# Expert blocks: who scales the second half of the results, VectorE or ScalarE

## What was changed

The two scaled results from `upb[1]` of a block are made by ScalarE, as those from `upb[0]` already were, and VectorE makes none. ScalarE's `take_results` takes bank 0 and then bank 1, at the same place in its order, ahead of `z_high`. Buffers, semaphores and the work of the other engines stay.

```diff
--- before.py
+++ after.py
@@ -2109,10 +2109,11 @@
                 if b >= YB:
                     before = b - YB
                     act.wait_ge(scattered[before % YB], 16 * SLOTS * (before // YB + 1))
-                act.wait_ge(up_ready, 2 * b + 1)
-                for t in range(2):
-                    nc.scalar.activation(y[b % YB][:, t, :], upb[0][:, t * E:(t + 1) * E], ACT.Copy,
-                                         scale=rows[b % XB][:, t, 257:258]).then_inc(y_ready[0], 1)
+                for j in range(2):
+                    act.wait_ge(up_ready, 2 * b + j + 1)
+                    for t in range(2):
+                        nc.scalar.activation(y[b % YB][:, 2 * j + t, :], upb[j][:, t * E:(t + 1) * E], ACT.Copy,
+                                             scale=rows[b % XB][:, 2 * j + t, 257:258]).then_inc(y_ready[j], 1)
 
             e = of_block(0)
             take_weights(0, e)
@@ -2153,23 +2154,12 @@
                 wait(dve, up_ready, 2 * (b - 1))
                 nc.vector.tensor_tensor(z_low[p][:], z[p][:], z_top[p][:], ALU.subtract).then_inc(z_low_ready, 1)
 
-            def take_results(b):
-                if b >= YB:
-                    before = b - YB
-                    dve.wait_ge(scattered[before % YB], 16 * SLOTS * (before // YB + 1))
-                dve.wait_ge(up_ready, 2 * b + 2)
-                for t in range(2):
-                    nc.vector.tensor_scalar(y[b % YB][:, 2 + t, :], upb[1][:, t * E:(t + 1) * E],
-                                            rows[b % XB][:, 2 + t, 257:258], None, ALU.mult).then_inc(y_ready[1], 1)
-
             split_x(0)
             for b in range(BLOCKS + 1):
                 if b + 1 < BLOCKS:
                     split_x(b + 1)
                 if b < BLOCKS:
                     split_z(b)
-                if b > 0:
-                    take_results(b - 1)
 
 
 def combine(nc, ctx, sems, sb_const, kept, mixed, gamma, beta, out):
```

## What the kernel has to compute

```python
z = _gelu(jnp.einsum('bsh,ehd->bsed', x, down_w) + down_b)
expert_out = jnp.einsum('bsed,edh->bseh', z, up_w)
moe_out = jnp.einsum('bseh,bse->bsh', expert_out, sparse)
return _layer_norm(x + moe_out, gamma, beta)
```

## Where the time went without the edit

| | |
|---|---|
| time, median of three runs | 3127.43 us (3116.17 to 3129.9) |
| profiled execution, own time | 3116.56 us |
| its span in the profile | 3114.8 us |
| mean granted clock of TensorE | 0.937 |
| expert blocks, first to last transposes | 2400.0 to 2865.5 us |
| PE, DVE, ACT, POOL busy over the span | 84%, 69%, 59%, 53% |

### Its profile

The page is one execution under the profiler, slowest core; times in us unless marked ns, Lnnn a source line. Parts: engine busy times, 40 slices in busy tenths (PEclk is TensorE's granted clock), DMA queues, the critical chain, the costliest instruction groups (busy, mean ns, idle before and its releaser), DMA issues. The chain is left out here.

```text
span 3114.8 us, 65487 instructions
## 1 busy us (share of the span) xinstructions
PE 2620.1 (84%) x22360; PEld 1866.6 (60%) x22360; DVE 2140.0 (69%) x4857; ACT 1823.3 (59%) x3739; POOL 1646.3 (53%) x2251
## 2 busy tenths in 40 slices
PE   3999589999999999999999999999841999999243
PEld 3988556655665656565555565565431888888121
DVE  2555467776777676767677777777554888888486
ACT  3565245656565656565565665655432777777475
POOL 0000245546675757666667676665534566666254
PEclk9999789999999999999999999999955999999666
DMA  7664376665665666674656656655355455554896
GB/s 152 178 175 109 57 74 77 79 74 87 87 95 78 98 79 97 83 98 75 96 82 94 89 88 88 93 83 74 59 138 137 140 151 157 150 158 122 226 288 186
DMA packets 397815, 354.38 MB, mean 114 GB/s; under 512 B 87172, under 2 KB 365912, under 8 KB 393912
## 3 DMA queue, kind: packets, MB, share of 16 engines
q1 hardware_dynamic: 366808, 281.66, 53.2%
q0 software_dynamic: 29568, 59.00, 6.0%
q10 hardware_dynamic: 1120, 9.63, 1.1%
HBM read 166.98 MB, written 101.82 MB: 86 GB/s over the span
## 5 line engine op out<-in xcount | busy, mean ns | idle before, releaser
L1378 DVE TENSOR_REDUCE a_mx<-a_sm 128x2 f32<-128x546 f32 x768 | 556.1, 724 | 314.7 <-PE a_sm L951 284.8
L1030 ACT ACTIVATE a_p<-a_st 128x546 f32<-128x546 f32 x768 | 476.7, 621 | 210.5 <-PE a_st L948 195.8
L948 PE MATMUL a_sm<-a_kst,a_qst 96*128 96x273 bf16 x1536 | 362.8, 288 | 92.1 <-DVE a_mx L1378 84.2
L2023 POOL DMA_INDIRECT results_scratch<-x_y,x_rows x304 | 293.5, 965 | 203.1 <-ACT x_y L2114 132.0
L948 PE MATMUL a_st<-a_qst,a_kst 98*128 98x273 bf16 x1536 | 313.4, 286 | 19.6 <-ACT a_p L1030 15.5
L951 PE MATMUL a_sm<-neg_diag,ident_bf 128*128 128x128 bf16 x1536 | 309.7, 222 | 0.0
L754 POOL TENSOR_SCALAR_AFFINE_SELECT a_p<-a_p 128x508 f32<-128x508 f32 (+1 forms) x384 | 248.5, 672 | 113.1 <-ACT a_p L1030 112.0
L788 POOL DMA_INDIRECT sorted_scratch<-g_x,g_slot_of x264 | 261.9, 992 | 73.4 <-issue 67.6
L948 PEld LDWEIGHTS a_sm<-a_kst,a_qst 96*128 96x128 bf16 x1536 | 151.2, 98 | 234.9 <-DVE a_mx L1378 174.5
L832 POOL TENSOR_TENSOR a_parts<-a_qkr,a_parts 96x1092 bf16<-96x1092 f32 x64 | 144.7, 2261 | 259.2 <-DVE a_parts L1173 259.1
L207 PE MATMUL t_prod<-t_w,t_pixT 128*128 128x191 f32 x1176 | 214.7, 332 | 27.0 <-ACT t_pixT L303 12.0
(11 more groups left out here) (309 smaller groups left out, 6572.1 us busy)
## 6 DMA issues: line engine op xcount, KB each, us to landing
a_qst<-a_parts SPq DMA_DIRECT2D x384, 102.4 KB
a_kst<-a_parts SPq DMA_DIRECT2D x384, 102.4 KB
t_pix<-x SPq DMA_DIRECT2D x42, 896.0 KB, 19.0
x_rows<-sorted_scratch SPq DMA_DIRECT2D x76, 384.0 KB, 3.6
f_r<-results_scratch SPq DMA_DIRECT2D x78, 336.0 KB, 7.8
f_h<-mixed_scratch SPq DMA_DIRECT2D x39, 336.0 KB, 5.8
out<-f_y SPq DMA_DIRECT2D x39, 336.0 KB, 4.1
mixed_scratch<-a_hr SPq DMA_DIRECT2D x64, 192.0 KB
```

The costliest lines, as they stand in the source:

```text
L948: last = pe.matmul(bank[:, t, 0:NT], left[0:rows, h, TILES[t]], right[0:rows, h, 0:NT], start=True, stop=not mask)
L1030: nc.scalar.activation(prob[h // HG][:, h % HG], st[:, :, 0:NT], ACT.Exp).then_inc(exp_done, 1)
L1378: nc.vector.tensor_reduce(mx[:, :, h], sm[:, :, 0:NT], AX.X, ALU.max).then_inc(max_done, 1)
L2023: nc.gpsimd.indirect_dma_start(out=kept["results"][:, :], out_offset=bass.IndirectOffsetOnAxis(ap=rows[b % XB][:, t, 256:257].bitcast(I32) ...
```

## Timing with the edit

New time over old: 0.9897, so faster.

| | before | after |
|---|---|---|
| median of four runs | 3128.66 us (3116.17 to 3131.27) | 3094.59 us (3088.27 to 3098.94) |
| profiled execution, own time | 3116.56 us | 3088.27 us |
| its span | 3114.8 us | 3086.5 us |
| mean granted clock | 0.937 | 0.937 |
| transposes of the expert blocks, first start to last group's start | 2400.0 to 2865.5, 465.5 us | 2396.9 to 2835.8, 438.9 us |

The changed kernel takes 0.9897 of the time before, 95% interval 0.9866 to 0.9929: 1.03% less, 34 us by the medians. The two profiled executions differ by 28.3 us, and 465.5 - 438.9 = 26.6 us of that lie in the expert blocks. The medians differ by 6 us more; single executions of one kernel spread by 10 to 18 us, which can cover that.

What follows compares the result with a forecast made beforehand. The prediction took a VectorE-ScalarE loop to bound the expert blocks before and TensorE after: 0.20 us of wait times 76 blocks is 15 us, 3127.4 - 15 is 3112, stated as 3113 us, 8 in 10 between 3101 and 3126.

Steps and rivals of the forecast that it cites:

- a loop through ScalarE and VectorE set 6.22 us: Expert blocks: x_st copies, gelu, z_top, z_low, two results and next x_top follow each other, setting 6.22 us per block.
- the loop would shrink to about 5.56 us: Expert blocks: taking VectorE's two results out shortens the loop by 0.66 us to about 5.56 us, below TensorE's 6.01.
- TensorE would be the new limit: Expert blocks: with the loop at about 5.56 us and ScalarE at about 5.6, TensorE's 6.01 us per block limits.
- its need was 6.01 us, and the gain "its wait and no more: 12.8 / 63 = 0.20 us": Expert blocks: TensorE needs 6.01 us per block; only its 0.20 us wait before the transposes is gained, 15 us over 76.
- ScalarE could carry four results, and z_high would still be in time: Expert blocks: ScalarE rises from 4.88 to about 5.6 us; z_high, about 0.7 us later after gelu, keeps some 3 us.
- Gelu moved earlier: Expert blocks, ScalarE: gelu itself moves earlier, while z_high comes about 0.7 us later after it; no size given for gelu.
- the clock might be granted less to a TensorE without pauses: Expert blocks: at clock 0.95, 6.01 us become 6.33 and the kernel takes about 3135 us; chance of slower 0.06.

## Afterwards

### Why the prediction was right in mechanism and wrong in size

The main cause: before, a ring over VectorE and ScalarE set the pace of the 76 expert blocks at 6.22 us. It runs from VectorE's mask of x (x_top) over ScalarE's copies (x_st) and gelu to VectorE's mask and subtraction of z (z_top, z_low), its two results, and the next mask of x. The change took 0.66 us of VectorE's work out of it, and the block fell to TensorE's own 5.85 us; 76 x 0.37 = 28 us, of which 26.6 us are seen in the expert blocks of the two profiles, out of 28.3 us in their spans and 34 us in the medians. The forecast was 3113 us, 15 us of gain; 3094.59 us were measured, below the lower bound of 3101.

- **That a loop through ScalarE and VectorE set 6.22 us: right, and shown.** With the two results kept on VectorE but put ahead of the split of z, where VectorE had waited 0.93 us, the kernel took 3099.5 us against 3127.4, and most blocks 5.85 us. With a useless VectorE operation of 0.69 us put into the loop of the changed kernel, it took 3123.3 us and a block 6.18.
- **That the loop would shrink to about 5.56 us: right.** With one of TensorE's five down products left out the changed kernel ran at 5.57 us a block, with ScalarE again waiting for x_top.
- **That TensorE would be the new limit: right.** It shows no pause in the steady blocks, and the block got shorter as soon as it had less to do.
- **That its need was 6.01 us, and the gain "its wait and no more: 12.8 / 63 = 0.20 us": this step failed.** The need is 5.85 us and the pause was worth 0.37. Both numbers came from the bars of the trace. From the start of the last two up products to the start of the transposes there were 0.60 us before and 0.22 after, so the pause cost 0.38 us, while its idle time was shown as 0.21: the rest lay under the bar of the matmul ahead of it, which reaches 0.17 us past the moment at which the next could start. For the same reason busy time of 6.01 us counts one such overhang in every block that pauses: 5.85 + 0.17 = 6.02. 0.37 x 76 in place of 0.20 x 76 is 28 us in place of 15, and 3127.4 - 28 = 3099 us would have been 5 us from the measured 3094.6 us.
- **That ScalarE could carry four results, and z_high would still be in time: right.** The two more are drawn 0.73 us long (0.74 had been taken), but take 0.62 us from start to the next operation's start, and ScalarE's busy time rose from 4.88 to 5.42 us a block where about 5.6 had been forecast. z_high ends at 2702.32 and the up products that need it start at 2703.64. Gelu moved earlier, as forecast: it begins 2.10 us ahead of the transposes, where it was 0.50 us before. ScalarE's new wait for the second bank is 0.44 us a block and holds nobody up.
- **That the clock might be granted less to a TensorE without pauses: it was not.** It is 1.00 in the same stretch, 2470 to 2530 us, before and after.

What stays open is the 6 us between the 28 us of the profiles and the 34 us of the medians. It is within the spread of single executions, and the code of no stage outside the expert blocks was changed; in the profiles of all six kernels of this case these blocks began anywhere from 2396.9 to 2411.8 us, though everything ahead of them is the same.

### What to carry to other kernels

Measure what a pause of TensorE costs by starts: the distance from the last matmul ahead of it to the first behind it, less the same distance where nothing waits. The idle time alone was 0.21 us of 0.38 here, and with half a mask more on VectorE, which made each block 0.06 us longer, no pause was shown at all. The weight loads' wait is only a hint: it was 0.34 us for the 0.38, but with the two results moved ahead in VectorE's order it was 0.16 us where nothing was lost. Where no engine but TensorE is near full and it pauses once per block, follow the chain round until it comes back to its own line: an operation in that ring can be moved to another engine or to a place in the same engine's order where it already waits. Here the second gave nearly as much (3099.5 against 3094.6 us, from 3127.4), but with less slack, 0.31 us in place of 1.32 us ahead of the up products; some blocks took 5.9 or 6.0 us there, and whether the slack is why was not tested.

### What the runs showed of the hardware

- The drawn end of a matmul pair lies 0.17 us behind the moment at which its successor can start (0.39 us drawn, 0.22 us between starts, at a granted clock of 1.00).
- The two scaled results of 128x192 out of PSUM cost about the same on either engine: drawn 0.73 us on ScalarE and 0.74 on VectorE, and 0.62 and 0.66 us from their start to the next operation's.
- A VectorE mask from SBUF of 128x512 took 0.42 us and one of 128x1024 took 0.69: halving it saved 0.27 us, not half of 0.69.
- TensorE kept a granted clock of 1.00 at 60.00 us busy in 60 as it had at 57.93.
